# Attention beside two graph gathers: steps further apart, and the matrix used one gather later

### What is the reference?

```python
xn = _layernorm(x)
# graph convolution, twice (l = 0, 1); src, dst: 100000 edges and the loops
h = x_l @ W[l]
agg = segment_sum(norm[:, None] * h[src], dst) + b[l]
x_l = relu(agg + x_l @ resW + resb)          # x_0 = xn
# attention, 8 heads of 64
q, k, v = split(xn @ w_qkv.T)
k, v = instance_norm(k), instance_norm(v)
dots = einsum('bhnd,bhne->bhde', k, v)       # sums over all nodes
out = einsum('bhnd,bhde->bhne', q, dots) / N @ w_out.T + b_out
x = x + x_2 + out
```

### Which lines change?

In the attention matrix, the nine steps of a tile are set further apart: the last one stands 3.3 turns after the first, where it stood 1.35 turns after. `attended`, which made two products of each normalized tile (with the residual weights and with `mat`), becomes two uses of a common `product`. `residual` makes the first product alone in the first gather, in marks 0.72 to 0.97, behind the matrix, which now has 0 to 0.72. `attended` makes the product with `mat` beside the second gather, in marks 0 to 0.95; it normalizes, transposes and copies each tile again. Their steps stand 0.4 turns apart, where they stood 0.2 to 0.4.

```diff
-        place = {"xn": 0.0, "turn": 0.15, "copy": 0.3, "project": 0.45, "keep": 0.6, "square": 0.8, "root": 1.0, "scale": 1.15,
-                 "multiply": 1.35}
+        place = {"xn": 0.0, "turn": 0.5, "copy": 0.9, "project": 1.3, "keep": 1.7, "square": 2.1, "root": 2.5, "scale": 2.8,
+                 "multiply": 3.3}
...
-    def attended(mat, res, c):
+    def product(weight, rows, bias, keep, c):
...
-        place = {"xn": 0.0, "turn": 0.2, "copy": 0.4, "multiply": 0.6, "keep": 1.0}
+        parts = len(bias) + (rows is not None)
+        place = {"xn": 0.0, "turn": 0.4, "copy": 0.8, "multiply": 1.2, "keep": 1.6}
...
                     DVE.wait_ge(*multiplied.at(t + 1))
-                    DVE.tensor_tensor(x_all[:, t, :], x_all[:, t, :], banks[:, s, 1, D:2 * D], ALU.add).then_inc(*dve.up())
-                    DVE.tensor_tensor(res[:, t, :], banks[:, s, 1, 0:D], b[:, 0, :], ALU.add).then_inc(*kept.up())
-                    DVE.wait_ge(*dve.now())
-                    DVE.tensor_tensor(x_all[:, t, :], x_all[:, t, :], b[:, 2, :], ALU.add).then_inc(*dve.up())
+                    keep(t, banks[:, s, 1, 0:D], b[:, 0, :]).then_inc(*kept.up())
...
                     PE.wait_ge(*copied.at(t + 1))
-                    for q, m in enumerate((rw, mat)):
-                        for k in range(2):
-                            mm = PE.matmul(banks[:, s, 1, q * D:(q + 1) * D], xnt[:, s, k * P:(k + 1) * P], m[:, k, :],
-                                           start=(k == 0), stop=(k == 1))
+                    for k in range(2):
+                        mm = PE.matmul(banks[:, s, 1, 0:D], xnt[:, s, k * P:(k + 1) * P], m[:, k, :], start=(k == 0), stop=(k == 1))
                     mm.then_inc(*multiplied.up())
...
+    def attended(mat, c):
+
+        def keep(t, product, bias):
+            DVE.tensor_tensor(x_all[:, t, :], x_all[:, t, :], product, ALU.add).then_inc(*dve.up())
+            DVE.wait_ge(*dve.now())
+            return DVE.tensor_tensor(x_all[:, t, :], x_all[:, t, :], bias, ALU.add)
+        return product(mat, None, (a["bout"],), keep, c)
+
+    def residual(res, c):
+
+        def keep(t, product, bias):
+            return DVE.tensor_tensor(res[:, t, :], product, bias, ALU.add)
+        return product(None, a["resw"], (a["gb"][0:1, :], a["resb"]), keep, c)
...
-                            use = attended(mat, res, e)
-                        run(gather, marked(matrix, 0.0, 0.6), marked(use, 0.6, 0.97))
+                            kept_x = residual(res, e)
+                        run(gather, marked(matrix, 0.0, 0.72), marked(kept_x, 0.72, 0.97))
                     else:
-                        run(gather)
+                        with ExitStack() as e:
+                            use = attended(mat, e)
+                        run(gather, marked(use, 0.0, 0.95))
```

More of the change, by code:

```diff
@@ L2039, in attention_matrix @@
         return {"vector": vector, "tensor": tensor, "scalar": scalar, "sync": sync}
-    def attended(mat, res, c):
+    def product(weight, rows, bias, keep, c):
         M = 2
-        rw = sb(c, "rw", [P, 2, D])
-        b = sb(c, "b", [P, 3, D])
+        rw = None if rows is None else sb(c, "rw", [P, 2, D])
+        b = sb(c, "b", [P, 2, D])
         xn = sb(c, "xn", [P, M, D])
@@ L2062, in vector @@
             yield 0.03
-            DVE.wait_ge(*w_in.at(64))
-            DVE.tensor_tensor(b[:, 0, :], b[:, 0, :], b[:, 1, :], ALU.add).then_inc(*dve.up())
-            DVE.wait_ge(*dve.now())
+            DVE.wait_ge(*w_in.at(16 * parts))
+            if len(bias) == 2:
+                DVE.tensor_tensor(b[:, 0, :], b[:, 0, :], b[:, 1, :], ALU.add).then_inc(*dve.up())
+                DVE.wait_ge(*dve.now())
             for at, step, t in order:
@@ L2084, in tensor @@
             yield 0.03
-            PE.wait_ge(*w_in.at(64))
+            PE.wait_ge(*w_in.at(16 * parts))
+            m = weight if rows is None else rw
             for at, step, t in order:
@@ L2115, in sync @@
             SP.wait_ge(*met.at(3))
[L2116 to L2119, removed]
+            if rows is not None:
+                SP.dma_start(rw[:], rows.rearrange("(k p) d -> p k d", p=P)).then_inc(*w_in.up(16))
+            for q, row in enumerate(bias):
+                SP.dma_start(b[:, q, :], row.broadcast_to([P, D])).then_inc(*w_in.up(16))
         return {"vector": vector, "tensor": tensor, "scalar": scalar, "sync": sync}
+    def attended(mat, c):
+        def keep(t, product, bias):
+            DVE.tensor_tensor(x_all[:, t, :], x_all[:, t, :], product, ALU.add).then_inc(*dve.up())
+            DVE.wait_ge(*dve.now())
+            return DVE.tensor_tensor(x_all[:, t, :], x_all[:, t, :], bias, ALU.add)
[4 more added lines that the diff above has]
+        return product(None, a["resw"], (a["gb"][0:1, :], a["resb"]), keep, c)
     def gcn1_project(layer, acc, res, table, there):
```

### Where does the old version spend its time?

One profiled execution on the slowest core, in us unless ns is written; L12 is line 12 of the kernel. 1 busy time (PEld: TensorE's weight loads), 2 busy tenths in 40 slices (PEclk: granted clock), 3 DMA queues, 4 the chain that ended last, 5 costly groups with the idle time before them and its releaser, 6 DMA issues. The chain is left out here.

```text
span 7056.8 us, 60448 instructions
## 1 busy us (share of the span) xinstructions
PE 4608.5 (65%) x18445; PEld 3327.4 (47%) x18445; DVE 4018.2 (57%) x8541; ACT 1155.1 (16%) x2513; POOL 3877.4 (55%) x3852
## 2 busy tenths in 40 slices
PE   6567777666572129999247777777777777536774
PEld 5445555534562116666134444555644444335664
DVE  9867777898676843222465555565344444463223
ACT  1324444300100002222121110000200000022221
POOL 0055555577187777777316555677277777503332
PEclk9778888856555559999568888898866666558997
DMA  1022222233101122222242222334233333421114
GB/s 48 32 85 71 71 72 69 85 93 90 32 8 19 20 47 58 62 53 58 76 149 86 77 77 77 88 102 99 74 103 103 103 103 103 80 85 46 49 47 136
DMA packets 299794, 517.46 MB, mean 73 GB/s; under 512 B 75114, under 2 KB 205534, under 8 KB 299346
## 3 DMA queue, kind: packets, MB, share of 16 engines
q0 software_dynamic: 166496, 370.06, 21.1%
q1 hardware_dynamic: 119188, 134.38, 5.7%
q10 hardware_dynamic: 13790, 9.16, 0.4%
HBM read 425.49 MB, written 87.84 MB: 73 GB/s over the span
## 5 line engine op out<-in xcount | busy, mean ns | idle before, releaser
L556 POOL DMA_INDIRECT row_slot<-table,idx_l x2496 | 2467.6, 989 | 1977.4 <-issue 883.6
L569 PE MATMUL pp<-row_slot,oh 128*128 128x256 f32 x4992 | 1814.3, 506 | 697.5 <-issue 355.1
L586 DVE TENSOR_TENSOR acc<-acc,pp 128x256 f32 x2496 | 1047.7, 420 | 1403.9 <-PE pp L569 1163.1
L569 PEld LDWEIGHTS pp<-row_slot,oh 128*128 128x128 f32 x4992 | 1146.7, 249 | 1274.0 <-issue 1050.6
L1363 POOL DMA_INDIRECT rows<-gat_table,gat_idx x1024 | 1082.9, 1058 | 461.7 <-issue 311.8
L525 DVE TENSOR_TENSOR oh<-iota_row,low_l 128x512 f32<-128x512 f32 x624 | 427.0, 684 | 0.9 <-ACTq L129 0.6
L267 PE MATMUL cnt<-at_hist,oh_hist 125*128 125x49 bf16 (+1 forms) x2624 | 278.5, 279 | 157.1 <-DVE at_hist L255 156.6
L1807 PE MATMUL ps_h<-xnt,w 128*128 128x512 f32 (+1 forms) x832 | 371.7, 582 | 5.6 <-ACT ht L1838 5.1
L1818 PE MATMUL ps_y<-w,ht 128*128 128x256 f32 x1568 | 355.7, 380 | 0.7 <-ACT ht L1838 0.5
L267 PEld LDWEIGHTS cnt<-at_hist,oh_hist 125*128 125x128 bf16 (+1 forms) x2624 | 252.0, 149 | 183.5 <-DVE at_hist L255 142.8
L1818 PEld LDWEIGHTS ps_y<-w,ht 128*128 128x128 f32 x1568 | 299.3, 191 | 83.2 <-issue 38.2
(11 more groups left out here) (537 smaller groups left out, 6871.2 us busy)
## 6 DMA issues: line engine op xcount, KB each, us to landing
row_slot<-table,idx_l POOLq DMA_INDIRECT x2496, 2.8
y<-outputs SPq DMA_DIRECT2D x28, 896.0 KB, 11.2
outputs<-ys SPq DMA_DIRECT2D x48, 512.0 KB, 2.9
table<-acc SPq DMA_DIRECT2D x21, 896.0 KB, 4.1
rows<-gat_table,gat_idx POOLq DMA_INDIRECT x1024, 2.4
y<-routed SPq DMA_DIRECT2D x14, 896.0 KB, 11.3
gat_partial<-result SPq DMA_DIRECT2D x16, 768.0 KB, 4.5
w<-in_w SPq DMA_DIRECT2D x24, 512.0 KB, 9.4
```

The costliest lines, as they stand in the source:

```text
L556: POOL.indirect_dma_start(row_slot[:, s, u, :], None, table, bass.IndirectOffsetOnAxis(ap=idx[:, g * U + u:g * U + u + 1], axis=0)).then_i ...
L569: mm = PE.matmul(pp[:, g % 2, u, :], oh[:, g // 2 % 2, g % 2 * U + u, :], row_slot[:, g % RING, u, :], start=True, stop=True)
L586: DVE.tensor_tensor(at, at, pp[:, g % 2, u, :], ALU.add).then_inc(*added.up())
```

### What were the times without the change?

| what | value |
|---|---|
| median of 3 runs | 7064.41 us |
| profiled execution: its own time | 7058.27 us |
| span of the profile | 7056.8 us |
| TensorE busy | 4608.5 us, 65% |
| VectorE busy | 4018.2 us, 57% |
| GpSimd busy | 3877.4 us, 55% |
| ScalarE busy | 1155.1 us, 16% |
| row gathers of all three gathers | 2496, 2467.6 us busy |
| their one-hot matmuls on TensorE | 1814.3 us busy |

### Faster or slower?

New time over old: 0.9761, so faster.

| | us |
|---|---|
| before, median of 4 runs | 7065.63 (7061.21 to 7067.07) |
| after, median of 4 runs | 6896.18 (6889.94 to 6900.51) |
| ratio after / before | 0.9761 (95% interval 0.9744 to 0.9777) |
| profiled execution, span | 7056.8 before, 6896.3 after |

The change saves 169 us by the medians and 160.5 us by the two profiled spans. In the traces nearly all of it lies in the first gather. From its first to its last row gather it took 1264.9 us (3677.7 to 4942.6) and takes 1094.6 us (3675.2 to 4769.8), 170.3 us less. The second gather, which now carries the product with `mat`, went from 1062.7 us to 1076.6 us, 13.9 us more. The stretch between them grew by 1.2 us.

A forecast was written before the change was run, and what follows sets the result against it. The prediction took the matrix stage of the first gather to be bound by order, not work. The first gather falls from 1264 to 1112 us and the second adds nothing: 7064 - 152 = 6912 us, range 6865 to 6985 us.

The forecast's parts named there:

- order and not work bound the matrix stage: First gather: the matrix stage bounds by order; GpSimd issues 60 row gathers in 100 us, TensorE 73% and VectorE 58% busy.
- the transposes' wait for the normalized tile: Matrix stage: TensorE's transposes wait 185.7 us for VectorE's normalized tile, 3.8 us in 49 turns; GpSimd then waits 216.3 us.
- every step had to stand further from its producer: Matrix steps 0.15 turns apart meet producers unfinished; 0.4 to 0.5 turns, two or more gather groups, should hide most waits.
- The sum: First gather, 832 row gathers: 1264 us before, 809 + 303 = 1112 us after, 152 us less.
- The step that was argued wrongly: Matrix stage after the change: TensorE near 90% busy, coupled to VectorE over two groups, so rate 0.74, not 0.77.
- the second gather takes the product with `mat` for nothing: Second gather: GpSimd sets the pace and TensorE has idle time, so the product, transposes and adds add nothing.
- The way to a slower kernel: Second gather: the product stalls it, 832 gathers at 0.60 instead of 0.79 cost 334 us, giving 7246 us; slower, chance 0.04.

### Why was the prediction right?

The kernel takes 6896.18 us; 6912 us were forecast, with 6865 to 6985 us as the range. The closeness is partly luck. The forecast saved 152 us in the first gather and added nothing to the second; measured were 170.3 us less in the first and 13.9 us more in the second, and the two errors nearly cancel. The mechanism was right in part.

**The main cause.** A turn is one tile's share of the matrix stage, the part of the first gather beside which the attention matrix is summed. In the kernel before, TensorE's projection of a tile and VectorE's squares of the same tile (summed for its norm) ran one behind the other in every turn, and each engine's long step starved the other of gather work: by the program only two groups of products may stand in PSUM between them. GpSimd then waited for its row buffers to come free, 216.3 us in the first gather. Moving the squares, and what follows them, 0.65 turns later, so that they stand beside the projection of the next tile, brought 157 us by itself; all the new distances together brought 163 us, and the whole change 169 us. In the changed kernel the squares do stand beside a projection, though the prediction had not asked for that. It is one way to keep the stall from GpSimd and not the only one: with the squares 0.5 turns later still, off the projection again, the changed kernel took 6893.01 us, since a turn has some 11 gathers there: TensorE's stall behind the squares came back (132.6 us from 3690 to 4400 us), but GpSimd waited for buffers only 9.4 us in that stretch.

**That order and not work bound the matrix stage: right.** With the same matmuls and vector operations in a new order, GpSimd's pace in 500 us of that stage rose from 294 to 374 gathers, and its wait for free slots in the first gather fell from 216.3 to 17.7 us. The row of that stretch, 3750 to 4250 us, in the kernel after (length, busy us and instructions of TensorE, its weight loads, VectorE, ScalarE and GpSimd, granted clock, DMA share, GB/s):

```profile
3750.00:4250.00 500.00, 392.66 (x1634) 244.58 (x1633) 338.83 (x701) 56.38 (x104) 386.37 (x374) 0.90 0.35 98
```

**That the transposes' wait for the normalized tile told why: wrong.** The prediction read 186 us of TensorE waiting for that tile as the cost. With the tile alone made 0.35 turns earlier this wait vanished and the kernel took 7054.48 us against 7060.13 us before. TensorE's wait for VectorE's adds rose instead, from 21.2 to 159.7 us in 710 us of the stage. VectorE was the late engine in both, because of the squares.

**That every step had to stand further from its producer: too wide.** In the kernel before, TensorE waited 185.7 us at the transposes, but 5.7 us at the attention's multiplications and not at all at the projections' matmuls. Distances of 0.15 to 0.2 turns cost next to nothing once the squares are late (6899.28 us), and distances of 0.3 to 0.9 turns for all steps left 48 us unearned where the squares fell apart from the projection (6945.31 us against 6896.85 us). That arrangement still brought 111 us, with the squares about as far behind a projection as before; how much of it comes from distance, and how much from the multiplication that it sets beside the squares, stays open.

**The sum.** The forecast split the 832 gathers by their marks, 599 to the matrix stage and 233 to the stage behind it, which makes the product with the residual weights, and gave each a rate. The first gather was forecast to go from 1264 to 1112 us; it went from 1264.9 to 1094.6 us. The rate of the matrix stage was taken as 0.74 gathers per us and was 374/500 = 0.75; that of the stage behind it was taken as 0.77 and was 119 in 150 us (4600 to 4750 us), 0.79. With these, 599/0.748 + 233/0.793 = 801 + 294 = 1095 us. The step that was argued wrongly is why the first rate would stay below 0.77: TensorE was said to be near 90% busy. TensorE was not near 90% busy: in those 500 us it was busy 392.66 us, 79%, also because its granted clock rose from 0.82 to 0.90, and the gather's matmuls took 417 ns instead of 449. What held the rate down is that GpSimd's own gathers were longer, 1037 ns each instead of 975 in the second gather before, where no other stage ran beside it.

**That the second gather takes the product with `mat` for nothing: nearly.** It cost 13.9 us, as GpSimd's mean gather went from 975 to 991 ns. With the new distances, keeping the product in the first gather gives the same time (6896.85 us): the move is not what made the kernel faster, though alone, with the matrix's old distances, it gave 79 us (6981.53 us) by letting more gathers fill each turn.

**The way to a slower kernel,** a second gather stalled to 0.60 gathers per us, did not come: its pace stayed at 78 in 100 us.

The Trainium skill (Perfetto Trace Analysis, Optimization Strategy) lists a gap that repeats on the engine that should be saturated as a possible sign that SBUF or PSUM has too little room for the next tile. GpSimd's waits in the kernel before, up to 5.2 us and some two in each turn, fit that sign, since the two PSUM slots couple the engines; but the runs show that they close without another buffer, by the order alone. Whether more slots would have closed it too was not tried.

### What carries over to other kernels?

When two in-order engines share a ring of few slots, try placing their long steps at the same point of the cycle, on different tiles: here two gaps became one. A wait that the trace names can be only where the stall surfaces. Before its length is booked as the gain, ask what the waiting engine would do next and whether that, too, needs the late engine. And an arrangement can look as good as another only because something else sets the pace: test it where there is no slack.

### What did the hardware show that was not expected?

TensorE's granted clock, a mean between its levels of 1.2 GHz (0.5) and 2.4 GHz (1.0), rose with the shorter gaps: 0.82 before, 0.90 after, 0.95 with the new distances alone, over 3750 to 4250 us. The gather's matmuls took 449, 417 and 402 ns there. So work that was not touched got shorter as well, which makes some 1.5 (an estimate) of the 3.9 us that the new distances alone save per turn (16.16 to 12.24 us). TensorE's idle share fell too (27%, 21%, 18%), but does not order the runs: with the squares alone moved the clock was 0.95 at 21% idle, and with all steps apart but the squares off the projection, in the old share, 0.88 at 20%. In these five kernels it was higher where TensorE's longest single wait was shorter: 4.5 us before, then, in the same order, 2.7, 2.5, 2.4 and 3.1 us. The clock was not varied by itself, so that this is its cause is not shown.

GpSimd's gathers lengthened beside certain VectorE operations. Most take 946 ns in all kernels (the median). In the matrix stage the mean was 1017 ns before and 1037 ns after, and some take up to 2 us in both; one that started 0.2 us after the squares, in the kernel after, took 1.86 us. The second gather of the kernel before shows which operations matter. VectorE did only two things there: it added products from PSUM, and it made the one-hot matrices by comparing two tensors in SBUF (L525). Of the 336 row gathers that ran beside such a comparison, 111 took over 1 us, up to 1.45 us; of the 495 others none took over 0.96 us. The squares, and the bias add that the second gather gained, have two inputs in SBUF too, and with that add and the new product the mean there went from 975 to 991 ns.

The Trainium skill (SBUF — State Buffer, SBUF: two separate sides) says that GpSimd and VectorE share a pair of SBUF ports under a lock held for a whole instruction, and that a vector operation with two SBUF inputs contends for it with a GpSimd operation that reads SBUF. The trace agrees in kind, as the gathers take their row numbers from the SBUF tile `idx`; that this lock is the reason no run shows, and another gather in the same trace began with the squares and took 0.95 us.
